# Attention: in units that mix a key tile, the mix is issued ahead of the two scores

### What is the reference?

```python
q = _split(lora_linear(x, Wq, bq, Bq, Aq))
k = _split(lora_linear(x, Wk, bk, Bk, Ak))
v = _split(lora_linear(x, Wv, bv, Bv, Av))
scores = jnp.einsum('bhqd,bhkd->bhqk', q, k) * SCALE
attn = jax.nn.softmax(scores, axis=-1)
out = jnp.einsum('bhqk,bhkd->bhqd', attn, v)
```

### What was edited?

In units that mix, the loop of `weigh` stands ahead of the two scores instead of behind maximum and fill. All else stays as it is, the fill plan included.

```diff
                         tiles = list(max_tiles(g, e)) if has_next(b, g) else []
+                        half, at = e // HALF_UNITS, e % HALF_UNITS
+                        for kt in MIX_UNITS.get(at, ()):
+                            weigh(b, n, g, half, kt)
                         score(n, g, e, 0)
                         score(n, g, e, 1)
                         for t in tiles[:1]:
@@
                             max_scores(b, g, n + 1, t)
                         taken = fill(b, g, n, plan[e][1], taken)
 
-                        half, at = e // HALF_UNITS, e % HALF_UNITS
-                        for kt in MIX_UNITS.get(at, ()):
-                            weigh(b, n, g, half, kt)
                         if at == HALF_UNITS - 1:
                             wait_taken(*taken)
                             sum_tile(n, half, POOLED)
```

### Where does the old version spend its time?

How to read it: one execution, slowest core, us unless ns; L and a number is a source line. 1 busy time by engine, 2 the same in 40 slices (tenths; PEclk the granted TensorE clock), 3 DMA queues, 4 the chain that set the end, 5 groups by cost and what they waited for, 6 DMA issues and landing times. The chain is left out here.

```text
span 2864.1 us, 36501 instructions
## 1 busy us (share of the span) xinstructions
PE 2648.5 (92%) x13043; PEld 1252.0 (44%) x13043; DVE 1587.8 (55%) x2104; ACT 1129.0 (39%) x1832; POOL 959.3 (33%) x544
## 2 busy tenths in 40 slices
PE   7999979999999689999999999999998877999998
PEld 5888855555555422232333223332322223444443
DVE  4788855444467655565566556665565522444343
ACT  2323222222222215665546645566555632222221
POOL 0000000000000116777667766667666760000000
PEclk9999989999999879999999999999999998999999
DMA  4133352100013130212122210213012003001100
GB/s 158 59 136 112 118 203 88 33 30 30 30 63 124 61 88 13 73 46 84 34 64 75 74 46 23 82 46 96 23 60 63 27 1 119 30 30 42 46 30 30
DMA packets 106720, 185.56 MB, mean 65 GB/s; under 512 B 12736, under 2 KB 29248, under 8 KB 106176
## 3 DMA queue, kind: packets, MB, share of 16 engines
q1 hardware_dynamic: 101952, 178.17, 19.0%
q10 hardware_dynamic: 4608, 5.31, 0.6%
HBM read 113.86 MB, written 69.34 MB: 64 GB/s over the span
## 5 line engine op out<-in xcount | busy, mean ns | idle before, releaser
L1835 ACT ACTIVATE att_probs<-att_score_ps,att_exp_scale 128x512 f32<-128x512 f32 x1024 | 644.7, 684 | 482.8 <-PE att_score_ps L2096 468.7
L1933 DVE TENSOR_REDUCE att_row_max<-att_max_ps 128x1 f32<-128x1024 f32 x512 | 608.9, 1219 | 294.0 <-PE att_max_ps L2079 292.8
L1735 POOL TENSOR_TENSOR att_prob_sums<-att_prob_sums,att_probs 128x1024 f32<-128x1024 f32 x256 | 598.9, 2355 | 55.0 <-ACT att_probs L1835 53.6
L2096 PE MATMUL att_score_ps<-att_queries,att_keys 98*128 98x512 f16 x1024 | 328.9, 390 | 52.3 <-ACT att_probs L1835 41.6
L1137 POOL TENSOR_TENSOR ffn_var_eps<-ffn_moments,ffn_eps 128x4 f32<-128x4 f32 x16 | 5.2, 324 | 1021.7 <-DVE ffn_moments L1245 1021.7
L2079 PE MATMUL att_max_ps<-att_keys,att_queries 96*128 96x512 f16 x1024 | 312.8, 395 | 27.2 <-DVE att_row_max L1933 14.1
L2109 PE MATMUL att_mix_ps<-att_probs,att_v 128*32 128x512 f32 x2048 | 274.6, 620 | 2.1 <-DVE att_z L1965 2.0
L2096 PEld LDWEIGHTS att_score_ps<-att_queries,att_keys 98*128 98x128 f16 x1024 | 81.0, 98 | 383.7 <-ACT att_probs L1835 235.1
L1731 POOL TENSOR_TENSOR att_prob_sums<-att_probs 128x1024 f32<-128x1024 f32 x64 | 149.9, 2357 | 292.9 <-ACT att_probs L1835 292.9
L1170 ACT ACTIVATE ffn_gated<-ffn_gate_ps,gate_scale 128x512 f32<-128x512 f32 x96 | 66.1, 688 | 400.0 <-PE ffn_up_ps L1349 397.1
L1279 DVE TENSOR_TENSOR ffn_hidden<-ffn_up_ps,ffn_gated 128x512 f32<-128x512 f32 x88 | 60.7, 690 | 258.8 <-ACT ffn_gated L1170 258.8
(11 more groups left out here) (213 smaller groups left out, 4484.2 us busy)
## 6 DMA issues: line engine op xcount, KB each, us to landing
rows<-after_stage SPq DMA_DIRECT2D x24, 1024.0 KB, 8.6
att_queries<-att_query_rows SPq DMA_DIRECT2D x32, 384.0 KB, 4.9
att_keys<-att_key_rows SPq DMA_DIRECT2D x32, 384.0 KB, 6.1
ret_x_t<-in_L_attn_x_T SPq DMA_DIRECT2D x8, 1024.0 KB, 7.5
ret_x_tok<-in_L_attn_x SPq DMA_DIRECT2D x8, 1024.0 KB, 5.5
after_stage<-kept SPq DMA_DIRECT2D x8, 1024.0 KB, 4.4
after_stage<-ffn_total SPq DMA_DIRECT2D x8, 1024.0 KB, 5.2
att_query_rows<-att_qk_hi SPq DMA_DIRECT2D x32, 256.0 KB
```

The source lines that it names most:

```text
L1735: nc.gpsimd.tensor_tensor(sums, sums, probs[:, kt % RING, heads], ALU.add).then_inc(pooled, 1)
L1835: nc.scalar.activation(probs[:, kt % RING, PAIR * pair + i], score_ps[:, i], ACT.Exp, scale=exp_scale[:, 0:1]).then_inc(exp_made, 1)
L1933: nc.vector.tensor_reduce(row_max[:, t:t + 1], max_ps[:, t % 2], AX.XY, ALU.max, negate=True).then_inc(maxed, 1)
L2096: nc.tensor.matmul(score_ps[:, i], keys[:, g % 2, j, kt * P:(kt + 1) * P], queries[:, g % 2, j, half * CHUNK:(half + 1) * CHUNK], start=Tr ...
```

### How fast was the old version?

| | |
|---|---|
| median of 3 runs | 2865.61 us (2863.93 to 2867.01) |
| profiled execution | 2865.91 us, span 2864.1 us |
| TensorE busy (matmuls) | 2648.5 us, 92% |
| VectorE busy | 1587.8 us, 55% |
| ScalarE busy | 1129.0 us, 39% |
| GpSimd busy | 959.3 us, 33% |
| granted TensorE clock, mean | 0.971 |

### What was predicted before the run?

The prediction took TensorE to bound the attention stage. It put 16 us on well filled and 46 us on thin mix units, less a few us in transfer waits: +58 us, so 2924 us, 8 times in 10 between 2890 and 2955.

### Did it help?

New time over old: 1.0346, so slower.

The changed kernel takes 2967.57 us (median; 2961.35 to 2969.24) against 2866.31 us for the kernel before in the same comparison: slower, ratio 1.0346, 95% interval 1.0332 to 1.0360, or 101 us. The time lies above the range forecast. The profiled execution spans 2967.4 us.

The account below looks back on a forecast made before the run.

Parts of the forecast that it names:

- TensorE bounds the stage, and the order alone decides: Attention stage: TensorE bounds it, its queue runs in program order; no work added or removed, 1.06 us of mix moves.
- Well filled units lose next to nothing: Well filled units: exponentials end after 1.84 us, the rest lasts 1.77 us, so nothing or some hundredths is lost.
- A thin unit loses about 0.85 us in the one looked at, 0.55 us on average: Thin units: the next unit's second score waits some 0.85 us in the one shown; 84 units at about 0.55 us.
- The units without a mix ... are long enough already: Units without a mix: they hold two maxima and are long enough already, so the mix ahead gains nothing there.
- The first mix of a half will wait for z: First mix of a half: meets z some 1 us earlier and will wait for it in thin steps.
- The sum of the waits: All mix units: 16 us well filled plus 46 us thin, a few us disappearing in transfer waits; sum +58 us.
- All 192 mix units priced by fill alone, at 0.15 or 0.55 us: Mix units: 108 well filled at about 0.15 us, 84 thin at about 0.55 us, more in the last two steps.
- The rival named in the forecast: Mix at the head hides existing exponential waits, half of 41.6 us returns, ending at 2845 us; faster by over 0.2%: 0.05.

### Why was the prediction wrong?

The forecast was 2924 us (2890 to 2955), slower; the change measured 2967.57 us. The direction and the place of the loss were right; the sum was 43 us short. The step that failed: it added up waits alone, over work of unchanged length, and had no term for TensorE's clock.

(A unit is two scores on TensorE and the work behind them; six of the sixteen units of a half also mix a key tile. Well filled and thin steps have many or few matmuls of other steps, the fill, in their units. `z` is made from the mix of a half, and the next half's first mix waits for it.)

The main cause of the measured loss is that the mix, about 1 us of TensorE work, no longer stands between a unit's scores and the next unit's. There it ran while ScalarE took the exponentials that the next scores need; ahead of the scores it covers nothing, and TensorE waits. The run that shows it moved the mix from ahead of the two scores to directly behind them, still ahead of maximum and fill: 2871.20 us, 7 us above the kernel before at 2864.44 instead of 103. The loss shows in two forms, 39.6 us in which the mix itself waits for the last exponential ahead of it (none before) and 9.6 us more in which the scores wait; that run removes both and does not tell them apart. These waits also lower the clock: the time at half clock in the attention stage went from 41.0 to 153.6 us, and over the whole kernel TensorE was busy 64 us longer and idle 39 us longer.

Point by point:

- **TensorE bounds the stage, and the order alone decides: right.** No instruction was added, and the difference lies in TensorE's waits and clock.
- **Well filled units lose next to nothing: right.** In the nine steps with 48 or more fill matmuls there, units 3 to 19 took between 0.8 us less and 1.9 us more, 0.6 us more on average; six units at 0.15 us had been forecast.
- **A thin unit loses about 0.85 us in the one looked at, 0.55 us on average: nearly right.** In the one looked at, the second score of the next unit began 1.90 us after the unit's first score; without waiting it would have been 0.96 + 0.2, so some 0.74 us were lost. In four thin steps (30 to 32 fill matmuls there) units 3 to 19 took 3.0 to 4.9 us longer, where six units at 0.55 make 3.3; three of these had 3.4 us at half clock.
- **"The units without a mix ... are long enough already": wrong.** In thin steps they are not, because the mix that follows them needs their second exponential, not only the first. With all mix units changed but unit 30, the mixes waited 18.5 us for exponentials in 35 places.
- **The first mix of a half will wait for z: right.** These waits rose from 2.0 to 14.4 us; the sum had no term of its own for them.
- **The sum of the waits: near, and partly by luck.** The waits of scores and mixes for exponentials and z rose by 61.6 us (43.6 to 105.2), and 62 us had been put. But 39.6 of them are the mix's own for exponentials, which had been put at nothing, and other waits fell by over 20 us (61.6 less the 39 us of idle time), where a few had been put; those of the maxima for VectorE fell from 14.1 to 4.1 us.
- **All 192 mix units priced by fill alone, at 0.15 or 0.55 us: too little in two places.** In unit 30 of each step the exponentials come late, because ScalarE turns out the row maxima and issues a transfer ahead of them. The mix waited 2 us there also in steps that were well filled before; changed by itself, this unit cost 21 us, 1.3 us a step, and most of that was clock, as idle time in the stage rose by 2.7 us and busy time by 14.6. And the last step, with no maxima and fill only from unit 23, lost 13.6 us in units 3 to 19 (27.14 to 40.73). There a mix unit and its neighbour took 3.06 us before, 3.91 with the mix ahead and the clock up, and 5.22 at half clock: 0.85 us of waits, where 0.55 and "more" had been put, and 1.31 us of clock, where nothing had been put.
- **The clock had no term at all: the largest miss.** With eight idle-filling matmuls ahead of unit 30's mix, which in the one stretch timed row by row started as late as without them (2.62 us behind the first score of the unit before), the time at half clock fell from 153.6 to 54.6 us and the kernel took 2939.99 us: 27.6 us back.

So of the 103 us, at least 27.6 are clock. The clock's share is larger than that: the eight matmuls cost time where there was no wait to fill, and they were not added in the last step, whose units 3 to 19 still had 23.9 us at half clock, and none in the kernel before. An upper estimate is 56 us, half of the 112.6 us more at half clock, as if TensorE had been busy through all of them. That leaves 47 to 76 us for the waits, for which 58 had been forecast; the exact split stays open. Not tested is a fill plan made for the new order, so the loss holds for the plan as it was.

The rival named in the forecast, that the mix at the head would hide waits that existed, did not show: the waits of the scores for exponentials rose from 41.6 to 51.2 us. With the mix ahead in unit 30 alone they did fall, to 30.2 us, but the mix's own new waits were 23.2.

### What carries over to other kernels?

In a queue that runs in order, ask of each piece of work which wait it covers, not only which inputs it needs: a piece between a producer and the next user of the same buffer may be worth its whole length there and nothing a few instructions earlier. Price a move unit by unit in its thinnest place, and look for units in which the other engine has an extra job. And where TensorE gains idle time, add a term for its clock, which the matmuls behind the wait pay.

### What did the runs show of the hardware?

Time at half clock cost less than half of itself here. At the end of one well filled step the changed kernel took 13.19 us at a mean granted clock of 0.74, which is 6.9 us at half clock. With eight matmuls that nothing needs put into the wait ahead of unit 30's mix, the clock stayed at 1.00, the mix started as late as before, and the stretch took 10.76 us: 2.43 us less, 35% of the time at half clock. The Trainium skill, "TensorE: Matmul & The Clock Gate", Terms, puts the penalty at about the throttled time times (1 - K/N), K/N being the share of clock pulses let through; at half clock that is 3.4 us for this stretch, as an estimate. The measurement decides. The trace shows one reason: behind unit 30 TensorE waits for exponentials in the same stretch, and at half clock some of that wait is filled (the first score of unit 31 waited 0.58 us in the changed kernel and 0.72 us with the clock up). Over the whole kernel, 99.0 us less at half clock (153.6 to 54.6) came with 27.6 us less time, 28%; that is a lower bound for the clock, as the added matmuls cost time of their own in other steps.

Useless matmuls in an idle gap made the kernel faster than leaving the gap, by 0.9% of the whole time (27.6 of 2967.57 us).
